# Moving the transposes of q and k to the front of a hand-written attention order

## Chip, cores and metric

One core of a Trainium2 chip runs the whole program. The metric is device time in microseconds (us) of one launch; the figure compared is the median of several runs. An engine is called by its place in the profile: PE (TensorE), DVE (VectorE), ACT (ScalarE), POOL (GpSimd), SP (SyncE).

## What is computed

Two layers, each attention and a mixture of experts, on x of 8 sequences x 512 tokens x 256 features, fp32. The change is in the first attention; cut to it, the reference is:

```python
B, T, D, H = 8, 512, 256, 16            # DH = 16
qkv = layernorm(x) @ Wqkv.T + bqkv      # split into q, k, v per head
q = q * rope + rotate(q) * (1 - rope)
k = k * rope + rotate(k) * (1 - rope)
att = softmax(where(causal, q @ k.T / sqrt(DH), -inf))
x = x + (att @ v) @ Wproj.T + bproj
...                                     # experts, second attention, second experts
```

## The kernel before

The first attention is `attention0_phase`. It works in pairs of heads: 8 pairs (`PAIRS`) in each of 8 sequences, 64 pairs in all, numbered on through the sequences. fp32 precision is kept by splitting values into a high and a low part that lie side by side in 64 rows per head (`q_stack`, `k_stack`).

The work of one pair is cut into named units:

- `qk`: PE transposes k and q of the pair (L631, 8 transposes) into a PSUM buffer; ACT copies both to SBUF (`kq_T`, L510).
- `a0`, `a1`, `a2`: PE makes the scores with queries as rows (L646, mask L651); DVE takes their row maxima (L462). After a2 DVE writes the negated maximum into `q_stack` (L468, L471).
- `m`: PE transposes q again, now with the maximum in it (L637), into the PSUM tile `pT`; ACT copies it out (L513).
- `b0`, `b1`, `b2`: PE makes the shifted scores with keys as rows (L660, mask L665); ACT takes the exponential (L517).
- `v0` to `v3`, `h`, `o` once per two pairs: PE multiplies by v (L679), ACT copies the heads out (L526), PE transposes them (L687) and DVE divides by the sum (L479, L481).

Once per sequence come `n` (DVE normalises the next sequence, L380), `x` (PE transposes it, L542; ACT and DVE split it, L493, L387), `p0` to `p3` (PE projects 128 tokens each to q, k, v of the next sequence, L535; DVE adds the bias, L393, L396), and `t`, `y` (output projection of the sequence before; DVE adds to x, L428).

POOL has one job here: for each of the four token tiles of the next sequence, as soon as DVE has added its bias, it applies the rotation and fills q_stack and k_stack (`stack_tile`, L212 to L228). `qk` of pair 0 of a sequence waits on PE for all four tiles (semaphore `stacked`).

The order of all units is written out by hand. `STEP` lists the units of one step with how many pairs ahead of the step each one works (`("qk", 3)` in step i is pair i+3), `BETWEEN` hangs the once-per-sequence units behind units of given pairs, and the loop makes one list `ORDER` that PE, ACT and DVE all walk through in that order. v, h and o fall only in steps where their pair number is odd: so steps with v units alternate with steps with an o.

PSUM is the other constraint. All of qk, a, b, x, p, t, y write into a ring of three buffers; the place in the ring is the unit's place in ORDER, and PE waits before a unit until the unit three places before it has been read out (`wait_taken`): by ACT for qk and b, by DVE for a, x, p, t, y.

The phase fills three steps ahead (steps -3 to -1), and then runs steps 0 to 63 and a drain. The step numbers below are taken modulo 8, by the pair that b works on: step 0 has x behind b1; step 1 has p0, p1, p2 behind b0, b1, b2; step 2 has p3, t, y; step 5 is where qk works on pair 0 of the next sequence.

Of the kernel before, what the change touches and what calls it, by code (L numbers as in the profile page):

```python
# [88 lines left out]
def attention0_phase(nc, g, t):  # L89

    W3 = 3 * D
    with ExitStack() as ctx:
        def sb(name, shape, dt=F32):
            return ctx.enter_context(nc.sbuf_tensor("a0_" + name, shape, dt))
# [4 lines left out]
        def sig(name, per_turn=0):  # L99
# [19 lines left out]
        qk = sb("qk", [P, TB, 2, H0, DH0])  # L119
# [35 lines left out]
        B_WIDTH = (S, S, 256)  # L155
        PROBS_AT = {0: 0, 1: S, 3: S + 384, 2: 2 * S}

        STEP = (("a0", 2), ("b0", 0), ("v0", -1), ("m", 1), ("a1", 2), ("qk", 3), ("b1", 0), ("o", -2), ("v1", -1), ("a2", 2),
                ("v2", -1), ("b2", 0), ("v3", -1), ("h", -1))
        BETWEEN = {("b1", 0): ("x",), ("b0", 1): ("p0",), ("b1", 1): ("p1",), ("b2", 1): ("p2",), ("b0", 2): ("p3",),  # L160
                   ("b1", 2): ("t",), ("b2", 2): ("y",), ("a2", 1): ("n",)}
# [1 line left out]
        for step in range(-3, B * PAIRS + 2):  # L163
            for what, ahead in STEP:
                if not 0 <= step + ahead < B * PAIRS or (what[0] in "vho" and (step + ahead) % 2 == 0):
# [2321 lines left out]
def build(nc, t, out):  # L2487

    with ExitStack() as ctx:
        g = Globals()  # L2490
        g.ident = ctx.enter_context(nc.sbuf_tensor("ident_f32", [P, P], F32))
        g.three_halves = ctx.enter_context(nc.sbuf_tensor("three_halves", [P, TB], F32))
        g.scratch = ctx.enter_context(nc.sbuf_tensor("scratch", [P, 16], F32))
        t["x3"] = nc.dram_tensor("x3", [B, P, TB, D], F32, kind="Internal").ap()
        t["sorted_x"] = nc.dram_tensor("sorted_x", [BLOCKS * SLOT_TOKENS, D], F32, kind="Internal").ap()
        t["sorted_y"] = nc.dram_tensor("sorted_y", [BLOCKS * SLOT_TOKENS, D], F32, kind="Internal").ap()
        with ExitStack() as room:
            g.x = room.enter_context(nc.sbuf_tensor("x", [P, NT, D], F32))
            attention0_phase(nc, g, t)

            nc.gpsimd.sem_clear(g.spent)
            g.row = [room.enter_context(nc.sbuf_tensor(f"row{k}", [P, NT], I32)) for k in range(2)]
            g.share = [room.enter_context(nc.sbuf_tensor(f"share{k}", [P, NT], F32)) for k in range(2)]
            g.slot_expert = room.enter_context(nc.sbuf_tensor("slot_expert", [1, MAPPED], I32))
            g.slot_block = room.enter_context(nc.sbuf_tensor("slot_block", [1, MAPPED], I32))
            with ExitStack() as weights:
                g.w1 = weights.enter_context(nc.sbuf_tensor("e0_w1", [P, KC, F0], F32))
                g.w2 = weights.enter_context(nc.sbuf_tensor("e0_w2", [P, FC0, D], F32))
                g.w1_first = [weights.enter_context(nc.sbuf_tensor(f"e0_w1_{part}0", [P, KC, F0], F32R)) for part in ("hi", "lo")]
                g.w2_first = weights.enter_context(nc.sbuf_tensor("e0_w2_hi0", [P, FC0, D], F32R))  # L2510
                with ExitStack() as normed:
                    g.y = normed.enter_context(nc.sbuf_tensor("y0", [P, NT, D], F32))
                    route0_phase(nc, g, t)
                experts0_phase(nc, g, t)
            attention1_phase(nc, g, t)
        experts1_phase(nc, g, t, out)
# [76 lines left out]
```

## Time and profile before

| | |
|---|---|
| runs (us) | 2810.92, 2818.84, 2817.37; median 2817.37 |
| profiled execution, own time | 2810.92 us |
| its span | 2808.9 us |
| PE / DVE / ACT / POOL busy | 2444.4 / 1828.7 / 1343.2 / 814.7 us |
| mean granted clock of PE | 0.933 of full |
| first attention in the span | about 50 to 577 us |

Busy times are sums over the whole span. "Granted clock" is the share of PE's full 2.4 GHz that it was allowed; it has two levels here, 1.0 and 0.5. A number in brackets behind a row of the timeline is the idle time of the engine just before it, and who ended it. A group of 8 steps, one sequence, takes 64.2 us in the middle of the phase.

### The profile page before, as it was taken

Reading aid. Unit: us, or ns where it says so; the run is one execution under the profiler, and the core shown is the slowest. Engines: PE = TensorE matmul, PEld = TensorE weight load, DVE = VectorE, ACT = ScalarE, POOL = GpSimd, SP = SyncE. Lnnn points to the kernel's source line nnn. Section 1 sums busy time; section 2 is a strip of 40 time slices with the busy share of each in tenths; the row PEclk is TensorE's granted clock in tenths of the full one; section 3 lists DMA queues with packets and bytes.
Section 4 is the critical chain, followed back from the end, with each engine's and each line's share of the span. In section 5 each row is a group of like instructions: output and inputs, shape, how many; then the busy total and the mean of one; then the engine's idle time right before and its main releaser. Section 6 shows DMA issues by size and latency. Waiting matters only on the chain. (4 is left out here: it accounts for less than half of the span.)

```text
span 2808.9 us, 53468 instructions
## 1 busy us (share of the span) xinstructions
PE 2444.4 (87%) x20412; PEld 2173.2 (77%) x20412; DVE 1828.7 (65%) x3234; ACT 1343.2 (48%) x2053; POOL 814.7 (29%) x1194
## 2 busy tenths in 40 slices
PE   4999999952899999745777888869999999999999
PEld 3666666631899999624666777769999999999999
DVE  7666666663688888679888878457454454544544
ACT  1555555620577777432334443434554545545454
POOL 4556666237000000145666655510000000000000
PEclk7999999975899999867899999989999999999999
DMA  9994000003677777556555455235222222232222
GB/s 300 330 329 152 2 2 2 2 29 124 201 234 231 240 230 236 166 155 155 130 144 134 133 130 139 59 121 158 93 80 97 85 91 85 80 97 86 91 78 87
DMA packets 194350, 373.31 MB, mean 133 GB/s; under 512 B 28708, under 2 KB 104680, under 8 KB 193128
## 3 DMA queue, kind: packets, MB, share of 16 engines
q1 hardware_dynamic: 184792, 343.31, 40.5%
q0 software_dynamic: 9360, 27.27, 2.8%
q8 instruction: 134, 2.20, 0.3%
q14 instruction: 64, 0.52, 0.1%
HBM read 336.95 MB, written 100.66 MB: 156 GB/s over the span
## 5 line engine op out<-in xcount | busy, mean ns | idle before, releaser
L2300 DVE TENSOR_TENSOR e_h_lo<-e_h,e_h_hi 128x512 fp32r<-128x512 f32 x320 | 222.1, 694 | 300.7 <-ACT e_h_hi L2376 300.7
L2438 PE MATMUL e_h_ps<-e_yT_hi,e_w_hi 128*128 128x256 f32 x1280 | 362.5, 283 | 3.0 <-ACT e_h L2362 2.2
L2454 PE MATMUL e_y_ps<-e_w_hi,e_h_hi 128*128 128x256 f32 x1280 | 358.9, 280 | 2.3 <-DVE e_h_lo L2300 2.2
L2438 PE MATMUL e_h_ps<-e_yT_lo,e_w_hi 128*128 128x256 f32 x1280 | 358.4, 280 | 0.0
L2438 PE MATMUL e_h_ps<-e_yT_hi,e_w_lo 128*128 128x256 f32 x1280 | 358.3, 280 | 0.0
L2454 PE MATMUL e_y_ps<-e_w_hi,e_h_lo 128*128 128x256 f32 x1280 | 355.4, 278 | 0.0
L2454 PE MATMUL e_y_ps<-e_w_lo,e_h_hi 128*128 128x256 f32 x1280 | 355.3, 278 | 0.0
L2376 ACT ACTIVATE e_h_hi<-e_h 128x512 fp32r<-128x512 f32 x320 | 202.2, 632 | 277.2 <-DVE e_h L2295 220.9
L2362 ACT ACTIVATE e_h<-e_h_ps,e_b 128x512 f32<-128x512 f32 x320 | 218.8, 684 | 174.9 <-PE e_h_ps L2438 152.6
L2295 DVE TENSOR_TENSOR e_h<-e_h,e_spread 128x512 f32<-128x512 f32 x256 | 176.9, 691 | 133.3 <-ACT e_h L2362 132.2
L462 DVE TENSOR_REDUCE a_top<-a_ring 128x2 f32<-128x1024 f32 (+3 forms) x256 | 204.2, 819 | 71.5 <-PE a_ring L651 70.0
L2438 PEld LDWEIGHTS e_h_ps<-e_yT_hi,e_w_hi 128*128 128x128 f32 x1280 | 243.5, 190 | 4.7 <-ACT e_h L2362 2.6
L2454 PEld LDWEIGHTS e_y_ps<-e_w_hi,e_h_hi 128*128 128x128 f32 x1280 | 240.8, 188 | 3.9 <-DVE e_h_lo L2300 3.4
L2438 PEld LDWEIGHTS e_h_ps<-e_yT_lo,e_w_hi 128*128 128x128 f32 x1280 | 241.6, 189 | 0.0
L2438 PEld LDWEIGHTS e_h_ps<-e_yT_hi,e_w_lo 128*128 128x128 f32 x1280 | 241.4, 189 | 0.0
L2454 PEld LDWEIGHTS e_y_ps<-e_w_lo,e_h_hi 128*128 128x128 f32 x1280 | 240.7, 188 | 0.2
L2454 PEld LDWEIGHTS e_y_ps<-e_w_hi,e_h_lo 128*128 128x128 f32 x1280 | 240.3, 188 | 0.0
L79 POOL TENSOR_TENSOR e_by_tile<-e_by_tile 128x4 f32<-128x4 f32 x24 | 8.7, 361 | 747.2 <-DVE e_by_tile L71 745.9
L517 ACT ACTIVATE a_probs<-a_ring 128x1024 f32<-128x1024 f32 (+1 forms) x192 | 168.8, 881 | 98.0 <-PE a_ring L665 96.7
L1290 PE MATMUL e_y_ps<-e_w_hi,e_h_hi 128*128 128x256 f32 x624 | 179.2, 287 | 2.1 <-DVE e_h_lo L1180 1.8
L1276 PE MATMUL e_h_ps<-e_xT_hi,e_w_hi 128*128 128x256 f32 x624 | 174.6, 280 | 1.6 <-DVE e_xT_lo L1173 1.6
L1276 PE MATMUL e_h_ps<-e_xT_hi,e_w_lo 128*128 128x256 f32 x624 | 174.2, 279 | 0.0
(364 smaller groups left out, 6835.8 us busy)
## 6 DMA issues: line engine op xcount, KB each, us to landing
e_w<-in_w SPq DMA_DIRECT2D x78, 1024.0 KB, 5.8
e_spread<-share_store SPq DMA_DIRECT2D x512, 128.0 KB, 2.9
a_keys<-rows_store SPq DMA_DIRECT2D x128, 256.0 KB, 4.9
a_queries<-rows_store SPq DMA_DIRECT2D x86, 256.0 KB, 5.0
a_running_hidden<-rows_store SPq DMA_DIRECT2D x42, 256.0 KB, 4.9
e_xs<-sorted_x SPq DMA_DIRECT2D x39, 256.0 KB, 5.0
sorted_y<-e_ys POOLq DMA_DIRECT2D x39, 256.0 KB, 6.0
e_stage_buf<-in_w_all SPq DMA_DIRECT2D x10, 512.0 KB, 4.2
```

The costliest lines, as they stand in the source:

```text
L79: pool.tensor_tensor(tmp, guess, guess, ALU.mult).then_inc(step.sem, step.tick())
L462: dve.reduce_max(top[r % 2][:, tb, :], banks(k)[:, :, at:at + (tb + 1) * P], AX.X).then_inc(top_taken.sem, top_taken.tick())
L517: act.activation(probs_of(s, r)[:, :, B_AT[i]:B_AT[i] + B_WIDTH[i]], banks(k)[:, :, 0:B_WIDTH[i]], ACT.Exp).then_inc(probs_ready.sem, prob ...
L1276: last = pe.matmul(h_ps[:, at:at + SLOT_TOKENS], l, r, start=(m == 0), stop=(m == len(ops) - 1))
L1290: last = pe.matmul(y_ps[n][:, 0:D], h_parts[a][:, f, n * P:(n + 1) * P], w2_parts[k][w][:, f, :], start=(f == 0 and m == 0), stop=(f == FC ...
L2295: dve.tensor_tensor(h[:, q % 2, :], h[:, q % 2, :], spread[r % SPREADS][:, :], ALU.mult).then_inc(scaled.sem, scaled.tick())
L2300: dve.tensor_tensor(h_parts[q % 2][1][:, :], h[:, q % 2, :], h_parts[q % 2][0][:, :], ALU.subtract).then_inc(h_lo.sem, h_lo.tick())
L2362: act.activation(h[:, q % 2, :], h_ps[q % 2][:, :], ACT.Silu, bias=b1[:, c:c + 1]).then_inc(h_ready.sem, h_ready.tick())
L2376: act.activation(h_parts[q % 2][0][:, :], h[:, q % 2, :], ACT.Copy).then_inc(h_hi.sem, h_hi.tick())
L2438: last = pe.matmul(h_ps[q % 2][:, cols], l, r, start=(m == 0), stop=(m == len(ops) - 1))
L2454: last = pe.matmul(y_ps[n][:, 0:D], h_parts[q % 2][a][:, n * P:(n + 1) * P], w2[b][:, c, :], start=(q == 0 and m == 0), stop=(q == CH - 1 ...
```

## The change

`("qk", 3)` moves from behind a1 to the front of STEP. No instruction is added or removed; PE, ACT and DVE walk through the new order, and with it every unit's place in the ring of three buffers and the unit it waits for.

```diff
-        STEP = (("a0", 2), ("b0", 0), ("v0", -1), ("m", 1), ("a1", 2), ("qk", 3), ("b1", 0), ("o", -2), ("v1", -1), ("a2", 2),
+        STEP = (("qk", 3), ("a0", 2), ("b0", 0), ("v0", -1), ("m", 1), ("a1", 2), ("b1", 0), ("o", -2), ("v1", -1), ("a2", 2),
                 ("v2", -1), ("b2", 0), ("v3", -1), ("h", -1))
         BETWEEN = {("b1", 0): ("x",), ("b0", 1): ("p0",), ("b1", 1): ("p1",), ("b2", 1): ("p2",), ("b0", 2): ("p3",),
                    ("b1", 2): ("t",), ("b2", 2): ("y",), ("a2", 1): ("n",)}
```

## Rows read from the trace of the kernel before

**Rows 1.** The page, part 1: busy time, share of the span, instructions.

```profile
PE 2444.4 (87%) x20412; PEld 2173.2 (77%) x20412; DVE 1828.7 (65%) x3234; ACT 1343.2 (48%) x2053; POOL 814.7 (29%) x1194
```

**Rows 2.** Windows of the first attention: stretch, length, busy and instructions, granted clock (PEclk), DMA.

```profile
128.40:570.00 441.60, 434.94 (x4952) 294.27 (x4948) 283.31 (x520) 259.22 (x338) 228.32 (x336) 1.00 0.27 87
```

**Rows 3.** Waits, 55 to 560 us: waiting line, releaser, total us, times, longest.

```profile
POOL a_turned L212 <- DVE a_qk L393: 179.7, 7, 29.4
...
PEld a_ring L660 <- DVE a_top L462: 8.5, 24, 1.5
PEld a_ring L646 <- ACT a_probs L517: 4.1, 22, 0.2
...
PE a_ring L631 <- POOL a_k_stack L228: 0.9, 6, 0.2
```

**Rows 4.** Timeline of POOL, one sequence: start, us, line, names, shapes, count.

```profile
338.87 1.00 POOL L212 TENSOR_TENSOR a_turned<-a_qk,a_unrope 128x128 f32<-128x128 f32 x2 [25.22 <-DVE a_qk L393]
...
374.23 0.73 POOL L228 TENSOR_TENSOR a_k_stack<-a_qk,a_k_stack 128x256 fp32r<-128x256 f32 x1
375.04 2.81 POOL L302 TENSOR_TENSOR x<-x,a_bias_proj 128x256 f32<-128x256 f32 x4
```

**Rows 5.** Timeline of PE: qk of pair 0, then p0, then the next qk of pair 0.

```profile
310.82 0.53 PE L631 MATMUL a_ring<-a_ident_r,a_k_stack 128*128 128x128 f32 x4 [0.16 <-POOL a_k_stack L228]
...
335.68 0.50 PE L535 MATMUL a_ring<-a_w_hi,a_xnT_hi 128*128 128x512 f32 x1
...
375.02 0.53 PE L631 MATMUL a_ring<-a_ident_r,a_k_stack 128*128 128x128 f32 x4 [0.15 <-POOL a_k_stack L228]
```

**Rows 6.** Timeline of PE: starts of units in steps 3 and 4.

```profile
296.02 0.50 PE L646 MATMUL a_ring<-a_kq_T 64*128 64x512 f32 x2
...
296.46 0.48 PE L660 MATMUL a_ring<-a_qT_max,a_kq_T 64*128 64x512 f32 x2
...
296.97 0.54 PE L637 MATMUL a_pT<-a_ident_r,a_q_stack 128*128 128x128 f32 x4
...
298.16 0.54 PE L631 MATMUL a_ring<-a_ident_r,a_k_stack 128*128 128x128 f32 x4
...
298.97 0.44 PE L660 MATMUL a_ring<-a_qT_max,a_kq_T 64*128 64x384 f32 x2
...
301.07 0.50 PE L646 MATMUL a_ring<-a_kq_T 64*128 64x512 f32 x2
...
301.72 0.50 PE L660 MATMUL a_ring<-a_qT_max,a_kq_T 64*128 64x512 f32 x2
...
308.45 0.50 PE L646 MATMUL a_ring<-a_kq_T 64*128 64x512 f32 x2
```

**Rows 7.** Timeline of ACT in step 3: the copy behind qk.

```profile
299.08 1.03 ACT L510 ACTIVATE a_kq_T<-a_ring 128x1024 fp32r<-128x1024 f32 x1 [0.48 <-PE a_ring L631]
```

**Rows 8.** Timeline of DVE in step 3: the maxima of a0 and a1.

```profile
296.67 1.23 DVE L462 TENSOR_REDUCE a_top<-a_ring 128x2 f32<-128x1024 f32 x1
298.27 1.29 DVE L462 TENSOR_REDUCE a_top<-a_ring 128x2 f32<-128x768 f32 x2 [0.38 <-PE a_ring L651]
```

**Rows 9.** Timeline of PE in the first sequence, steps 5 and 6.

```profile
112.23 0.50 PE L660 MATMUL a_ring<-a_qT_max,a_kq_T 64*128 64x512 f32 x2 [1.23 <-DVE a_top L462]
...
114.19 0.51 PE L637 MATMUL a_pT<-a_ident_r,a_q_stack 128*128 128x128 f32 x4 [1.35 <-DVE a_q_stack L471]
...
115.57 0.53 PE L631 MATMUL a_ring<-a_ident_r,a_k_stack 128*128 128x128 f32 x4 [0.16 <-POOL a_k_stack L228]
...
128.40 0.50 PE L646 MATMUL a_ring<-a_kq_T 64*128 64x512 f32 x2
```

**Rows 10.** Windows around PE's waits in the first two sequences, columns as in Rows 2.

```profile
75.10:78.60 3.50, 3.50 (x14) 3.01 (x13) 0.61 (x1) 0.78 (x1) 0.00 (x0) 0.51 1.03 356
...
112.70:116.10 3.40, 1.89 (x28) 1.47 (x23) 3.08 (x4) 1.62 (x2) 3.24 (x5) 1.00 1.08 349
116.10:122.90 6.80, 6.80 (x53) 3.85 (x51) 3.59 (x8) 3.67 (x4) 5.06 (x16) 0.50 1.07 340
```

## Prediction

> **What bounds the kernel now.** I read the page first: PE is busy for 87% of the span [rows 1], so it is the first suspect everywhere. The change touches only the first attention, so the next view is the windows of that stretch. From 128.4 to 570 us PE is busy for 434.94 of 441.6 us, at full clock [rows 2]. POOL is busy for only 228 us of it, and an average would call it idle half the time.
>
> The list of waits says where PE's few gaps are, and it shows something that the average hides [rows 3]. The ring of three PSUM buffers costs PE 24 short waits for DVE's maxima (8.5 us) and 22 for ACT's exponentials (4.1 us), 12.6 us in all. And six times qk waits for POOL's last k_stack, 0.9 us in total. That is tiny, but POOL itself waits for nothing except for DVE's biased q and k, 7 times, once per sequence. So POOL starts with p0 and then runs without a break until it releases qk of pair 0.
>
> The timeline of POOL confirms it: first L212 at 338.87, last L228 from 374.23 to 374.96 [rows 4]. Its next instruction is the bias for x, at 375.04. The four tiles cost 36.09 us end to end. On PE, p0 starts at 335.68 and the qk that needs the tiles at 375.02 [rows 5], 0.06 us after POOL is done. So each sequence is a cycle of two arcs:
>
> - arc 1, p0 to qk of pair 0: 375.02 - 335.68 = 39.34 us. It is set by POOL (3.19 us from p0 to POOL's start, 36.09 of POOL, 0.06), and by PE too, which arrives only 0.15 us too early.
> - arc 2, qk of pair 0 to the next p0: 335.68 - 310.82 = 24.86 us [rows 5]. It is PE's alone; POOL has nothing to do in it but its bias.
>
> Both make 64.2 us. PE and POOL are balanced on arc 1 to within 0.2 us.
>
> **What the change does to PE's ring.** No work is added. With qk in front, the ring's neighbours change: qk waits for the exponential of b1, a0 for the maxima of a2, b0 for the exponential of b2, a1 for the copy of qk, b1 for a0's maxima, a2 for b0, b2 for a1's maxima. I walked a step with o through this order, counted from the start of qk. Its own units last, from the starts in [rows 6]: qk 0.81 (298.16 to 298.97), a0 and b0 0.95 (296.02 to 296.97), m and a1 1.19 (296.97 to 298.16). ACT's copy begins 0.92 us after qk began and takes 1.03 [rows 6, 7]; it is done at 1.95, and a1 wants to begin at 2.23. The maxima of a0 begin 0.65 us after a0 (296.02 to 296.67) and take 1.23 [rows 6, 8]: done at 2.69, and b1 wants to begin at 2.95. The maxima of a1 begin 0.83 us after a1 and take 1.29: done at 4.35, b2 wants to begin at 4.54. So every wait fits with 0.1 to 0.3 us to spare, and the ring waits should nearly vanish.
>
> What is that worth? A step with o takes 5.05 us (296.02 to 301.07), of which I read 0.09 as a wait for ACT before the last a0; a step with v takes 7.38 (301.07 to 308.45), and its a0 to b0 takes 0.65 where the unhindered one takes 0.44 (296.02 to 296.46), so 0.21 is a wait [rows 6]. That is 0.30 us per two steps, at most about 10 us for the 64 steps, which agrees with the 12.6 us of [rows 3]. The gain counts only where PE sets the pace, and on arc 1 POOL does. The cover for it there is gone already.
>
> **What the move does to the two arcs.** This is the main term. qk of pair 0 is in step 5. It now comes ahead of a0, b0, m and a1 of its step: 298.16 - 296.02 = 2.14 us of PE's work leave arc 1 and join arc 2 [rows 6]. p0 sits behind b0 of step 1, and now has that step's qk in front of it: another 0.81 us leave arc 1 and join arc 2. But arc 1 can't get shorter, since POOL needs its 36.09 us. So PE arrives 0.15 + 2.14 + 0.81 = 3.1 us too early for qk of pair 0, plus about 0.4 of ring waits saved on the way, and stands still for some 3.5 us. Queued behind this qk in PE's order are a0, b0, m, a1 and all the rest of the step, which need nothing from POOL, and DVE and ACT run dry behind them. Arc 1 stays at 39.34 us.
>
> Arc 2 gets longer by 2.14 + 0.81 = 2.95. One new ring wait falls on it: p0 now stands three places behind qk and needs ACT's copy, which is done 0.92 + 1.03 + 0.05 = 2.00 us after qk's start, while PE gets there after 0.81 + 0.95 = 1.76 [rows 6, 7]. That adds 0.24. The saved ring waits take off 0.30 for each pair of steps, and two such pairs (steps 5, 6, 7, 0) lie in arc 2; step 0 has some more from the normalisation, so I take 0.75. Arc 2: 2.95 + 0.24 - 0.75 = +2.44 us.
>
> There are six full arcs 2 (qk of sequence 1 to p0 of sequence 7, counting from 0): 6 x 2.44 = 14.6. Behind the last qk of pair 0 there is no further p0: +2.14 for the units that now come after it, -1.2 for the saved waits of eight steps, +0.9. In the filling steps and up to the first p0, which are slow and held by DVE, an earlier qk hides a part of itself; I take -1, with bounds of -2 and +1. Sum of the order's own effect: 14.6 + 0.9 - 1.0 = +14.5 us.
>
> **What the stall does to PE's clock.** Seven times PE now stands for about 3.5 us. The trace has one place in this phase like it: in the first sequence PE waits 1.23 us and then 1.35 us for DVE, less than 4 us before 116.1 [rows 9]. The clock is 1.00 up to 116.1 and 0.50 from 116.1 to 122.9, though PE is busy for all 6.8 us of that [rows 10]. The price: from that qk to the end of step 6 it takes 128.40 - 115.57 = 12.83 us [rows 9], where the same units take 308.45 - 298.16 = 10.29 [rows 6], so 2.54 us are lost. It falls on arc 2, which PE sets. A shorter stretch at half clock stands at 75.1 to 78.6 us [rows 10], 3.5 us long, worth about half, 1.3. The six stalls that are new (the first sequence has its drop already) are longer than those rows' waits, so I expect a drop in nearly all; some of a drop may lie within the stall and cost nothing. I take 2.0 us each, between 1.3 and 2.54: 6 x 2.0 = +12.0, with bounds of 0 and 15.2.
>
> The Trainium skill (TensorE: Matmul & The Clock Gate, Part 1) says that "the default state is throttled, and activity releases the throttle": an engine that has stood still comes back at 1.2 GHz and must earn 2.4 again. By that rule every stall is followed by a slow stretch, and the time is the forecast's; without it the sum would stop at +14.5. The rows at 112.7 and 116.1 agree with the rule.
>
> **Sum.** 14.5 + 12.0 = +26.5 us. Against the profiled execution's own 2810.92 us (span 2808.9 and 2.0 around it) that is 2837.4. That execution was the fastest of three, 6.5 us under the median of 2817.37. I set the sum on the median: 2844 us.
>
> **Rivals.**
>
> *The stall, but the clock holds.* Arc 2 grows by 2.44, and PE's gap of 3.5 us is too short or falls badly for a drop. For it: the drop in [rows 10] came behind two waits and much short work, not behind one. Against it: one gap of 3.5 us is more than both those waits together. 2817.4 + 14.5 = 2832.
>
> *Faster: the chain of POOL is not a floor.* The ring waits go, and POOL's four tiles are ready by the time that PE arrives. Then all 12.6 us of [rows 3] could be gained, and 0.9 of POOL's waits with them: 2817.4 - 12 = 2805. Point of decision: POOL would have to finish 2.95 us sooner, 8% of its 36.09. Against it: POOL's instructions follow each other without a gap for the whole 36 us [rows 4], and it can't start sooner against p0, since p0, its a0 and b0 and DVE's work behind them keep their order.
>
> *No measurable change.* The stall is there but arc 2 grows less, because more waits leave it than I count (1.5 us in place of 0.75), and the clock holds: 6 x 1.7 + 0.2 - 2 = +8, 2825 or less.
>
> **How the numbers follow.** Forecast, stall and clock drops: 0.66. Stall alone: 0.20. No measurable change: 0.09. Faster: 0.05. A time within 0.3% (8.4 us) of before is about what a measurement of this kernel can't tell from no change. Stall alone gives +14.5, which is slower too: slower 0.86, same 0.09, faster 0.05. The range: the low end takes the stall alone, with 6 us for the spread of the runs of before and my unit durations: 2826. The high end takes every drop at its full price (+3.2) and 0.1 us of lengthening in each of the some 35 steps that PE sets (+3.5), and a further drop or two: 2856.
>
> **What would show it.** Right: the row at L631 behind POOL a_k_stack L228 grows from 0.9 us to some 20 to 25 us over 6 or 7 times, the longest 3 to 4; POOL's total wait for DVE a_qk grows from 179.7 us by 6 x (2.4 to 5); the waits for a_top and a_probs fall below 5 us together; steps with o take 4.96 and steps with v 7.17 us away from the stall; a sequence takes 66.6 us, or 68 to 69 with clock drops; PE's granted clock dips once per sequence behind the stall. The rest of the kernel, from 577 us on, is the same but shifted. Wrong: a sequence of 64 us or less, a POOL chain under 35 us, ring waits that appear at a new place in every step (a0 behind a2's maxima has the least slack, 0.07 us, and would cost up to 0.2 in 32 steps), or steps longer than 5.0 and 7.2 us because transposes and scores overlap worse in the new neighbourhood.

## The result and the profile after

The changed kernel took 2862.71 us (median of 4 runs, 2859.18 to 2864.36), the kernel before 2818.11 (2810.92 to 2820.43): ratio 1.0161, 95% interval 1.014 to 1.0182. The direction was right, the size was not: +44.6 us against +26.5 forecast, and outside the range of 2826 to 2856.

First the list of waits of the changed kernel from 55 to 600 us, the rows that answer to [rows 3] (waiting line, releaser, total us, times, longest):

```profile
POOL a_turned L212 <- DVE a_qk L393: 221.9, 7, 32.8
...
PEld a_ring L631 <- POOL a_k_stack L228: 33.3, 7, 6.3
PE a_ring L631 <- POOL a_k_stack L228: 31.4, 7, 6.0
...
PEld a_ring L646 <- DVE a_top L462: 2.5, 2, 1.4
...
PE a_ring L535 <- ACT a_kq_T L510: 1.0, 6, 0.2
```

PE's wait for POOL has grown from 0.9 to 31.4 us in seven places. The short waits for DVE's maxima and ACT's exponentials, 12.6 us in [rows 3], are nearly gone, as forecast: 3.4 us are left for the maxima and none for the exponentials. The new wait of p0 for ACT's copy is there, 0.17 us each time where 0.24 was worked out. The timeline of POOL in the third sequence, against [rows 4]:

```profile
222.12 0.98 POOL L212 TENSOR_TENSOR a_turned<-a_qk,a_unrope 128x128 f32<-128x128 f32 x2 [32.72 <-DVE a_qk L393]
...
257.43 0.72 POOL L228 TENSOR_TENSOR a_k_stack<-a_qk,a_k_stack 128x256 fp32r<-128x256 f32 x1
258.23 2.79 POOL L302 TENSOR_TENSOR x<-x,a_bias_proj 128x256 f32<-128x256 f32 x4
```

From 222.12 to 258.15 is 36.03 us: POOL's chain is as long as before, to 0.1 us. On PE, the same three places as in [rows 5], with the unit in front of the stall (PE standing still in front of qk of pair 0) and the starts of the steps behind it:

```profile
253.56 0.42 PE L679 MATMUL a_pO<-a_probs,a_v 128*32 128x128 f32 x8
258.21 0.61 PE L631 MATMUL a_ring<-a_ident_r,a_k_stack 128*128 128x128 f32 x4 [4.23 <-POOL a_k_stack L228]
...
259.25 0.79 PE L646 MATMUL a_ring<-a_kq_T 64*128 64x512 f32 x2
...
267.42 0.79 PE L646 MATMUL a_ring<-a_kq_T 64*128 64x512 f32 x2
...
276.52 0.50 PE L646 MATMUL a_ring<-a_kq_T 64*128 64x512 f32 x2
...
290.60 0.50 PE L535 MATMUL a_ring<-a_w_hi,a_xnT_hi 128*128 128x512 f32 x1 [0.17 <-ACT a_kq_T L510]
...
329.87 0.60 PE L631 MATMUL a_ring<-a_ident_r,a_k_stack 128*128 128x128 f32 x4 [4.23 <-POOL a_k_stack L228]
```

Arc 1 (p0 to qk of pair 0) is 329.87 - 290.60 = 39.27 us, before 39.34. Arc 2 (qk of pair 0 to the next p0) is 290.60 - 258.21 = 32.39 us, before 24.86: +7.53 where 2.44 + 2.0 were forecast. The step behind the stall takes 8.17 us from a0 to a0 (259.25 to 267.42), and the one after it 9.10 (to 276.52). The windows say why; the clock is the figure before the last two:

```profile
247.68:258.40 10.72, 6.49 (x87) 3.40 (x87) 5.29 (x8) 4.68 (x6) 10.33 (x17) 1.00 0.01 2
258.40:272.10 13.70, 13.70 (x98) 8.66 (x97) 5.45 (x9) 6.55 (x8) 2.62 (x4) 0.50 0.00 1
272.10:330.10 58.00, 53.57 (x619) 37.32 (x617) 37.11 (x68) 30.93 (x41) 35.37 (x53) 1.00 0.01 2
330.10:343.70 13.60, 13.60 (x98) 8.60 (x96) 5.45 (x9) 6.50 (x8) 2.58 (x4) 0.50 0.00 1
```

From 258.4 to 272.1 us PE is never idle by the profile's account and still has half its clock, twice as long as the 6.8 us of [rows 10]. It is so behind each of the six later stalls; around the first one, of 6.0 us, the half clock lasts 17.1 us (111.8 to 128.8). The phase as a whole: POOL's first starts lie at 78.70 us (sequence 1) and 508.79 (sequence 7), before at 79.41 and 467.25, so the six periods took 42.3 us more; the head 0.7 less; and from the last start to the last projection matmul (624.30 us, before 577.48) 5.3 more. That is the whole +46.8 of this phase. The profiled execution (2870.76 us, not one of the four) was the slowest one of the changed kernel, with some 13 us more in the stages behind the phase, where no instruction changed; the medians don't show these.

### The profile page after: what moved, and what is told of

It reads as the page before. It is cut to its first block and busy times, and to the rows that moved or that the text cites. A ratio compares the mean times of both kernels' runs of the same rounds, so it can differ in the third digit from the quotient of the medians.

```text
span 2868.8 us, 53469 instructions
## 1 busy us (share of the span) xinstructions
PE 2463.3 (86%) x20412; PEld 2184.7 (76%) x20412; DVE 1834.4 (64%) x3234; ACT 1346.7 (47%) x2053; POOL 815.4 (28%) x1194
```

## Experiments

The ratios are against the kernel before on the same chip, with 95% intervals: 2816.03 us for the filler, both runs with the shorter chain alone and the run that holds back pair 0 only; 2814.86 for the run with pairs 0 and 4 held back, both delays and the version that follows; 2815.75 for the filler behind the stall and for the last try. Theory A: POOL's chain makes PE stand still, and the larger part of the loss is the clock falling behind the stall. Rivals: the new neighbourhood of units is slow by itself; or the stall is not POOL's.

**Keep PE busy through the stall.** The wait for POOL is moved behind 18 matmuls whose result is overwritten.

```diff
-                if (what, s, r) == ("qk", s, 0):
-                    pe.wait_ge(stacked.sem, stacked.at(2 * TB, s))
...
+                if what == "qk" and r == 0 and s:
+                    for _ in range(18):
+                        pe.matmul(ring[k][:, 0:S], ident_r[:, :], w_hi[:, 0, 0:S], start=True, stop=True)
...
+                    if r == 0:
+                        pe.wait_ge(stacked.sem, stacked.at(2 * TB, s))
```

> The changed kernel, with 18 matmuls of 512 columns into the still free ring buffer ahead of each qk of pair 0 (sequences 1 to 7), before PE waits for POOL; they are overwritten. They fill about 3.9 of the some 4.3 us in which PE stood still. Theory A (the stall is POOL's and stays; beyond it most of the loss, 5.6 us per sequence, is the clock falling behind it): PE's clock stays at 1.00 from 130 us to the end of the phase, p0 to qk stays 39.3 us, qk to p0 is 26.8 us in place of 32.4, a sequence takes 66.1 us, and the time is about 2862.7 - 6.5 x 5.6 = 2826. Theory B (the new neighbourhood of the units itself is slow and the clock is a symptom): the time stays at 2862 or above.

Measured: 2825.44 us, ratio 1.0041 (1.0027 to 1.0055). The timeline of PE, and the windows from there on:

```profile
248.87 4.40 PE L615 MATMUL a_ring<-a_w_hi,a_ident_r 128*128 128x512 f32 x18
253.27 0.54 PE L634 MATMUL a_ring<-a_ident_r,a_k_stack 128*128 128x128 f32 x4
...
254.08 0.50 PE L649 MATMUL a_ring<-a_kq_T 64*128 64x512 f32 x2
```

```profile
253.30:282.60 29.30, 29.13 (x356) 19.69 (x356) 19.15 (x37) 20.52 (x26) 2.80 (x4) 1.00 0.01 2
```

The clock holds from sequence 2 on, and a sequence takes 66.1 us (POOL's starts at 217.07 and 283.19) in place of 71.7. Only the first sequence, whose stall is longer (6 us) than the filler, still has a stretch of 13.7 us at half clock. 37 of the 45 us of loss are gone, with the order, POOL's chain and the time at which qk can start all as in the changed kernel. In the traces the phase ends 32.8 us sooner (last projection matmul at 591.48 in place of 624.30), which is the six later slow stretches; the other 4.5 us between the medians stand outside the phase and have no cause shown. So the larger part is the clock's. The rest, 66.1 - 64.2 = 1.9 us per sequence, is the order's own.

**Shorten POOL's chain.** The same arithmetic in fewer, longer instructions: 8 per tile in place of 13.

```diff
-                for e in range(2):
-                    engine.tensor_tensor(pairs_of(turned[:, q])[:, :, :, e], ...
+                engine.tensor_tensor(both(turned[:, :])[:, :, :, :, e], both(qk[:, n])[:, :, :, :, 1 - e], ...
...
-            for at in (0, DH0):
-                engine.tensor_tensor(q_stack[m][:, n, :, at:at + DH0], straight[:, 0], turned[:, 0], ...
+            engine.tensor_tensor(q_stack[m][:, n, :, 0:2 * DH0].rearrange("p h (u d) -> p h u d", d=DH0),
+                                 twice(straight[:, 0]), twice(turned[:, 0]), ALU.add)...
```

With the changed order:

> The changed order, with the same work of POOL done in 8 instead of 13 instructions per tile (the halves of q and k together, both copies in one instruction). From the rows (128 elements 0.48 us apart, 256 elements 0.69, 512 elements 1.27) POOL's chain should shrink by some 3.4 us per sequence to about 32.7. Theory A (POOL's chain is the floor of p0 to qk): p0 to qk falls from 39.3 to 35.9 us, the stall of PE from 4.3 to 0.9, the clock holds, qk to p0 is 26.8, a sequence 62.7 us: about 2808, faster than before. Rival (the stall comes from the order on DVE or the ring, not from POOL): 2862 as changed.

Measured: 2825.24 us, ratio 1.0034 (1.002 to 1.0048). The chain shrank to 33.3 us, 2.8 less and not 3.4, and the stall to 1.46 (4.0 in the first sequence). That the stall follows POOL's chain one to one (4.23 - 2.8) rules out the rival. But the clock did not hold: it fell behind four of the six stalls of 1.46 us, and at the one of 4.0. Two sequences with the same stall, one where it fell and one where not:

```profile
243.76 0.53 PE L631 MATMUL a_ring<-a_ident_r,a_k_stack 128*128 128x128 f32 x4 [1.45 <-POOL a_k_stack L228]
...
381.59 0.54 PE L631 MATMUL a_ring<-a_ident_r,a_k_stack 128*128 128x128 f32 x4 [1.45 <-POOL a_k_stack L228]
```

```profile
243.80:258.00 14.20, 14.20 (x106) 9.16 (x108) 5.45 (x9) 6.81 (x8) 2.77 (x4) 0.52 0.00 1
381.60:395.00 13.40, 13.40 (x172) 8.83 (x172) 7.71 (x15) 9.42 (x12) 2.81 (x4) 1.00 0.01 2
```

In nearly the same time the first ran 106 matmuls, the second 172. Where the clock held, a sequence took 63.3 us (147.16 to 210.43), less than the 64.2 of before; where it fell, up to 69.0. I had expected that so short a stall is free. The half clock ended 11 to 14 us after the end of the stall, and in the changed kernel, with the same units behind a stall three times as long, 14 us after it.

The same shorter chain with the order of before:

> The order of before with the same shorter chain of POOL. Theory A says that POOL's chain and PE were balanced to 0.15 us, so PE sets the pace at once: 7 x 0.15, 1 us gained at most, 2817. Rival (POOL alone set the pace before): 7 x 3.4, 24 us gained, 2794.

Measured: 2812.22 us, ratio 0.9988 (0.9978 to 0.9998), a sequence in 63.9 us. Theory A as forecast: with the old order PE takes over at once, and 2.8 us less of POOL are worth 0.3 us a sequence. (The phase ends at 576.74 in place of 577.48 us; 1 us at most was forecast, which lies within the interval.)

**Hold back one unit.** The changed order, but qk of pair 0 stays behind a1.

```diff
-        STEP = (("qk", 3), ("a0", 2), ("b0", 0), ("v0", -1), ("m", 1), ("a1", 2), ("b1", 0), ...
+        STEP = (("qk", 3), ("a0", 2), ("b0", 0), ("v0", -1), ("m", 1), ("a1", 2), ("late", 3), ("b1", 0), ...
+        BEHIND_A1 = (0,)
...
+                if what in ("qk", "late"):
+                    if (what == "late") != (r_ in BEHIND_A1):
+                        continue
+                    what = "qk"
```

> The changed order, but qk of pair 0 of each sequence stays behind a1, all others at the front. Its a0, b0, m and a1 (2.14 us) go back ahead of the wait for POOL, so the stall falls from 4.3 to 2.2 us and qk to p0 from 26.8 to 24.6 at full clock. If so short a stall leaves the clock alone: a sequence takes 63.9 us, about 2815, the same as before. If the clock falls as it does behind 4.3 us, about 5 us more per sequence: 2848.

Measured: 2838.91 us, ratio 1.0084 (1.0067 to 1.01). The stall is 2.05 us, as the 2.14 us of moved work say, in six places, and the clock falls behind each, for 10.2 us; a sequence takes 68.3, where 63.9 were worked out at full clock. With pair 4's qk held back too (`BEHIND_A1 = (0, 4)`):

> The changed order with qk of pairs 0 and 4 behind a1, POOL as before. Against the run with only pair 0 held back, p0 no longer has a qk of its step ahead of it: the stall falls from 2.1 to about 1.3 us and qk to p0 by 1.05 us to 23.6. At full clock a sequence takes 39.3 + 23.6 = 62.9 us and the time would be 2807. But 1.46 us of stall let the clock fall in 5 of 7 sequences, at 5.6 us each: if it falls as often here, 28 us more, 2835; I expect something between, 2820.

Measured: 2824.86 us, ratio 1.0034 (1.0021 to 1.0047). The stall is 1.25 us, and the clock still falls behind every one, for 6.8 or 10.2 us; a sequence takes 65.9 or 67.3. The short waits for the maxima and the exponentials are gone in both, and the slow clock costs more than they gave.

**A stall without the change.** The order of before, and POOL made slower by instructions whose result is not used, in front of the last tile: three of them in the cut, one in the other run.

```diff
+                    for _ in range(3 if s and n == TB - 1 else 0):
+                        pool.tensor_tensor(straight[:, :], turned[:, :], turned[:, :],
+                                           ALU.add).then_inc(turn_step.sem, turn_step.tick())
+                        pool.wait_ge(turn_step.sem, turn_step.at(turn_step.n, s))
```

> The order of before, with one more instruction of POOL (128x512, 1.3 us, its result is not used) in front of the last tile of sequences 1 to 7. The stall of PE in front of qk of pair 0 becomes 0.15 + 1.3 = 1.45 us. The stall alone costs 7 x 1.3 = 9 us: 2825. If the clock falls behind it in most sequences whatever the order of units is, 5 us for each: 2850 or so.

Measured: 2835.49 us, ratio 1.0076 (1.0058 to 1.0095). The stall is 1.26 us. Behind four of the six later ones the clock falls for 6.8 us, and the sequence takes 67.8; behind one it falls for 3.4 us and behind the last not at all. The stall alone adds 1.26 - 0.15 = 1.1, to 65.3: a drop of 6.8 us costs 2.5.

> The same with three such instructions: the stall is 0.15 + 4.0 us, nearly that of the changed kernel (4.3), with the order of before. Stall alone: 7 x 4.0 = 28 us, 2844. With a clock drop of 13.7 us and 5.6 us of cost behind each, as in the changed kernel: 28 + 37 = 65, 2881. If the long drops belong to the new order, the drops are 6.8 us and cost 2.5: 2862.

Measured: 2858.02 us, ratio 1.0144 (1.0127 to 1.0162). The stall is 3.5 us (4.4 in the first sequence). The clock falls behind each, mostly for 10.2 us, twice for 13.7 and once for 6.8; it is back 7 to 10 us after the end of the stall, once 14. With a stall of 3.5, the old order and 10.2 us of half clock a sequence takes about 71.1 us: 3.4 for the stall and 3.5 for the clock. So the old order with this stall loses 43.2 us, nearly as much as the whole change (44.6), but from other parts: the changed order pays 1.9 us a sequence by itself and 5.6 for the clock. The slow stretch is mostly longer behind the new order, which alone doesn't show that the order is the reason, since the stalls differ too. The next run keeps the stall.

**What sets the length of the slow stretch.** 16 unneeded matmuls over all rows, now behind the stall.

> The changed kernel with 16 unneeded matmuls of 512 columns over all 128 rows behind PE's wait for POOL and ahead of the qk of pair 0 (sequences 1 to 7); they are overwritten. The stall stays at 4.3 us, so the clock falls. The question is what sets how long it stays down, 13.7 us in the changed kernel and 6.8 to 10.2 with the order of before. If it is what PE does right behind the stall (transposes of 128 columns and matmuls over 64 rows there), the dense stream brings the clock back sooner, within 7 us, and a sequence takes 71.7 + 16 x 0.43 - 5.6 + 2.9 = 75.9 us or less. If it is a matter of the stall alone, the stretch at half clock stays at 13.7 us and a sequence takes about 77.

One run: 2857.06 us, 41.3 above the kernel before, where the changed kernel, with less to do, lay 44.6 above. That difference is not in this phase, which ends at 625.59 us, 1.3 later than in the changed kernel. The stall is unchanged at 4.22 us. The added matmuls, the window of the slow stretch and the rest of the sequence:

```profile
257.32 5.86 PE L630 MATMUL a_ring<-a_w_hi,a_ident_r 128*128 128x512 f32 x16 [4.22 <-POOL a_k_stack L228]
```

```profile
254.64:261.47 6.83, 4.15 (x10) 3.28 (x11) 0.00 (x0) 0.00 (x0) 5.33 (x7) 0.50 0.00 0
261.00:325.90 64.90, 63.51 (x721) 44.33 (x719) 42.39 (x77) 37.35 (x48) 32.26 (x49) 1.00 0.01 2
```

The half clock lasts 6.8 us, of which PE is busy for 4.15; the rest lies within the stall and costs nothing. It ends 4.2 us after the stall, in the changed kernel 14 us after one of the same length. So what PE does behind the stall decides how long it lasts there. (The clock also fell at another moment: here 1.5 us into the stall, in the changed kernel 0.3 us behind its end. So the 6.8 and 13.7 us are not to be compared as they stand, but the times after the stall are.) The sequence takes 71.7 us, the same as in the changed kernel and less than the 75.9 expected. From the end of the stall to qk (257.32 to 263.02) it is 5.7 us, where the added matmuls take 3.9 at full clock, by the 4.40 for 18 above; so the clock costs 1.8 in place of 5.6, and the 3.8 saved pay for the 3.9 added. The expectation had put the added matmuls at 6.9 us, their length at half clock. Which property of the units counts was not separated.

**The version that follows.** POOL's short chain and qk of pair 0 behind a1: now PE should come last everywhere.

> POOL's work in 8 instructions per tile (chain measured at 33.3 us) and the changed order with qk of pair 0 kept behind a1. POOL then needs 3.19 + 33.3 + 0.06 = 36.5 us from p0 to qk of pair 0, and PE without any wait 39.34 - 4.3 + 2.14 = 37.2 us: PE arrives last, there is no stall and no clock drop. qk to p0 at full clock is 26.76 - 2.14 = 24.6. Theory A: a sequence takes 61.8 us in place of 64.2, the ring waits are gone, and the time is 2816 - 7 x 2.4 = 2799, faster than both kernels. Rival (the order at the front brings nothing, POOL's shorter chain all of it): 2812, as with the order of before.

Measured: 2795.65 us, ratio 0.9932 (0.9919 to 0.9944), faster than both kernels. No row of PE waiting for POOL is left in its trace. The timeline around qk of pair 0, to be held against [rows 5] and the rows of after:

```profile
239.07 0.49 PE L651 MATMUL a_ring<-a_kq_T 64*128 64x512 f32 x2
...
241.00 0.26 PE L656 MATMUL a_ring<-a_mask_ts,a_half_eye 64*128 64x128 bf16 x4
241.19 0.54 PE L636 MATMUL a_ring<-a_ident_r,a_k_stack 128*128 128x128 f32 x4
```

```profile
128.00:560.00 432.00, 425.70 (x4969) 293.87 (x4969) 289.54 (x525) 262.23 (x339) 211.38 (x216) 1.00 0.27 89
```

qk starts at 241.19 where a unit of PE ends, and POOL had been done since 240.6. A sequence takes 61.95 us, 2.2 less than before, at full clock. The order at the front is worth 1.95 of that (61.95 against 63.9 with the same POOL and the order of before). A last try:

> Like the fastest one so far (short chain of POOL, qk of pair 0 behind a1), but pair 4's qk is held back too, so p0 does not wait for ACT's copy of it (0.24 us). PE then needs 37.2 + 0.8 = 38.0 us from p0 to qk of pair 0 against POOL's 36.5, and 23.6 to the next p0: 61.6 us a sequence against 61.95, 2 us in all: 2794. If the ring waits of the old place of that qk come back, the same as that one: 2796.

Measured: 2795.54 us, ratio 0.9937 (0.9923 to 0.995): 61.9 us a sequence, no different.

## Why the prediction was right and wrong

- *POOL's chain is the floor of arc 1.* Right. It stayed at 36.0 us and arc 1 at 39.3, the stall is where it was placed, and it follows POOL's chain when that is cut or stretched.
- *PE arrives too early.* Right in kind, forecast 3.5 us, measured 4.23. The difference goes with the next point: the steps in between got shorter than worked out.
- *The ring waits vanish.* Right. The steps came out shorter than worked out: with o 4.79 to 4.83 us instead of 4.96, with v 7.04 instead of 7.17. A pair of steps got 0.58 us shorter (12.43 to 11.85), where 0.30 was taken off. I had held that to be the most there was because it agreed with the 12.6 us of [rows 3]; but those are waits of the weight loads (PEld) and set no limit to what PE can gain. Where the further 0.13 to 0.17 us of each step lay is not shown.
- *The order's own effect, +2.44 us per arc 2.* Measured 1.9 (66.1 against 64.2 in the run with the filler), for the same reason.
- *A clock drop behind nearly every stall.* Right, and the first-named rival (the clock holds) is out.
- *The price of a drop, 2.0 us between 1.3 and 2.54.* This is the step that failed: the term 6 x 2.0 = 12.0 of the sum. At full clock arc 2 would have taken 0.82 + 4.82 + 7.04 + 4.83 + 8.07 + 1.18 = 26.76 us by its own steps; it took 32.39, so a drop cost 5.63. Its price per microsecond at half clock was nearly right: 2.54 / 6.8 = 0.37 in [rows 9, 10], 5.63 / 13.7 = 0.41 after. Its length was not. I took the one stretch of 6.8 us as the longest that could come, and reasoned that a part of it would lie in the stall. But that one was seen behind another wait and with the old order. In the changed kernel, from the second stall on, the slow stretch lies wholly behind the stall and lasts 13.7 us, and the run with the added matmuls behind the stall shows that what PE does there decides: 4.2 us instead of 14 after the stall's end. The same step put the first sequence's drop at nothing because it had one already; its half clock grew from 6.8 to 17.1 us, and its period by 71.79 - 66.81 = 4.98 us, some 3.1 more than the order's 1.9. In the sum: of the phase's 46.8 us the order's own share is 6 x 1.9 - 0.7 (head) - 0.3 (tail, 5.3 less one drop) = 10.4 us, forecast 14.5; the clock's is the other 36.4, forecast 12.0. The filler's run agrees: it takes 32.8 us off the phase and leaves the first sequence's drop, those 3.1, standing.

The Trainium skill (TensorE: Matmul & The Clock Gate, Part 1) says that activity releases the throttle. The trace agrees that full speed must be earned again, but not that being busy by the profile's account is enough: PE was busy without a gap from 258.4 to 272.1 us and stayed at half clock, and with other instructions in the same place the clock was back after 4.15 us of work. The Trainium skill (TensorE: Matmul & The Clock Gate, section "Why this matters for your kernels") advises against idle gaps of more than about 3 us between bursts of matmuls; here the clock fell behind gaps of 1.2 to 1.5 us, in most places though not in all. The measurement decides.

## What to carry to other kernels

An engine at 52% of a stretch (POOL) can be its bound, if its work is one unbroken chain between two fixed points of another engine's order. Before a unit is moved forward, look at which chain releases it and how late that chain is: here 0.15 us. So the move of 2.95 us of PE's work lengthened the cycle by all that it didn't win back in ring waits, 1.9 us. With POOL's chain 2.8 us shorter and qk of pair 0 left in its old place, the same move won 1.95 us. And price a new stall of TensorE not by its own length but with the slow stretch behind it, whose length can't be read from a stretch elsewhere; it cost three times what the order itself added (5.6 against 1.9 us), and 18 unneeded matmuls removed it.

## What was not expected of the hardware

- A stall of 1.2 to 1.3 us was followed by half clock in all six places of one run; with 1.46 us the clock fell in four of six, and with 1.26 us and the old order in five of the six later places. In the traces without a stall there (the kernel before, the filler, the order of before with the shorter chain, the last two versions) it fell in none of these six places.
- Unneeded matmuls made the changed kernel faster by 37 us when they filled the stall. Behind the stall, 16 of them lengthened the phase by only 1.3 us, though they are 3.9 us of work in each of seven sequences.
- For POOL, the same elements in fewer instructions are cheaper, but not by much: 13 to 8 per tile saved 0.7 us of 9.0.
